# A decoder layer with sorted experts: four shared groups on each side of the routed experts, rows loaded by tile

**Trace summary.** One profiled execution on the slowest core, in us unless ns is written; L12 is line 12 of the kernel. 1 busy time (PEld: TensorE's weight loads), 2 busy tenths in 40 slices (PEclk: granted clock), 3 DMA queues, 4 the chain that ended last, 5 costly groups with the idle time before them and its releaser, 6 DMA issues.

```text
span 1336.9 us, 26588 instructions
## 1 busy us (share of the span) xinstructions
PE 1165.6 (87%) x8496; PEld 1023.2 (77%) x8497; DVE 695.9 (52%) x2067; ACT 456.8 (34%) x774; POOL 789.5 (59%) x583
## 2 busy tenths in 40 slices
PE   6875899999998999799857999999999996684876
PEld 5664899999998998577645888888888874574665
DVE  5882777768777776664311332233333244544634
ACT  3884333433333342321112333333333322212312
POOL 6899888886887862027794645865653045514300
PEclk9996999999999999699978999999999997887988
DMA  8896465564655642629866455554543255515312
GB/s 288 272 294 178 95 196 161 149 201 136 164 162 172 160 134 102 240 94 336 317 233 254 153 170 187 204 198 163 195 166 110 95 183 164 163 58 180 87 54 57
DMA packets 100424, 231.35 MB, mean 173 GB/s; under 512 B 10896, under 2 KB 10896, under 8 KB 97792
## 3 DMA queue, kind: packets, MB, share of 16 engines
q1 hardware_dynamic: 87520, 168.60, 41.0%
q0 software_dynamic: 12832, 61.88, 13.5%
HBM read 143.50 MB, written 86.93 MB: 172 GB/s over the span
## 4 chain that ended last, share of the span: by engine, by line
PE 66%; POOL 13%; issue 7%; DMA 6%; DVE 5%; ACT 2%; SPq 1%; POOLq 0%; DVEq 0%; ACTq 0%
PE ps L755 24%; PE ps L627 19%; PE ps L641 5%; POOL sorted_rows L1443 5%; PE ps L705 4%; POOL o_g L1493 4%; PE ps L692 3%; PE ps L745 3%; DMA m_x<-x_rows 2%; PE ps L585 2%; PE ps L614 2%; POOL a_diag L1363 2%; POOL n_rstd L1374 1%; PE ps L737 1%; DMA e_x<-sorted_rows 1%
## 5 line engine op out<-in xcount | busy, mean ns | idle before, releaser
L627 PE MATMUL ps<-c_kvh,c_gh 128*128 128x256 f32 (+1 forms) x640 | 201.6, 315 | 9.6 <-DVE c_za L1067 9.5
L755 PE MATMUL ps<-e_ws,e_xTh 128*128 x632 | 206.2, 408 | 2.0 <-DVE e_xTl L1037 1.2
L1410 POOL TENSOR_TENSOR c_kvl<-c_kv,c_kvh 128x2304 fp32r<-128x2304 f32 x32 | 165.4, 5167 | 71.7 <-ACT c_kvh L833 69.9
L627 PE MATMUL ps<-c_kvh,c_gl 128*128 128x256 f32 (+1 forms) x640 | 190.8, 298 | 0.0
L627 PE MATMUL ps<-c_kvl,c_gh 128*128 128x256 f32 (+1 forms) x640 | 190.6, 298 | 0.0
L1456 POOL TENSOR_TENSOR e_ws<-e_w,one 128x3072 fp32r<-128x3072 f32 x17 | 90.1, 5302 | 126.8 <-PE ps L755 126.5
L692 PE MATMUL ps<-m_xTh,e_ws 128*128 128x512 f32 x512 | 161.1, 393 | 3.0 <-DVE m_xTl L1037 3.0
L755 PEld LDWEIGHTS ps<-e_ws,e_xTh 128*128 128x128 f32 x632 | 114.8, 192 | 23.7 <-issue 2.8
L627 PEld LDWEIGHTS ps<-c_kvh,c_gh 128*128 128x128 f32 x640 | 122.5, 191 | 12.2 <-DVE c_za L1067 6.5
L1037 DVE TENSOR_TENSOR e_xTl<-ps,e_xTh 128x512 fp32r<-128x512 f32 x79 | 54.7, 692 | 145.7 <-ACT e_xTh L929 145.5
L1048 DVE TENSOR_TENSOR c_zb<-ps,c_qT 128x160 f32<-128x160 f32 (+2 forms) x384 | 70.5, 239 | 113.3 <-PE ps L627 89.3
(11 more groups left out here) (169 smaller groups left out, 2444.5 us busy)
## 6 DMA issues: line engine op xcount, KB each, us to landing
e_w<-in_weights POOLq DMA_DIRECT2D x18, 1536.0 KB, 7.2
sorted_rows<-zeros SPq DMA_DIRECT2D x16, 1280.0 KB, 8.3
e_x<-sorted_rows SPq DMA_DIRECT2D x79, 256.0 KB, 2.7
sorted_results<-m_x SPq DMA_DIRECT2D x79, 256.0 KB, 2.0
c_kT<-in_ctx SPq DMA_DIRECT2D x32, 384.0 KB, 7.3
a_xT<-in_x_segments_columns SPq DMA_DIRECT2D x32, 256.0 KB, 4.3
a_x<-in_x_segments SPq DMA_DIRECT2D x32, 256.0 KB
x_reversed<-a_x SPq DMA_DIRECT2D x64, 128.0 KB, 3.5
```

The source lines that it names most:

```text
L627: last = nc.tensor.matmul(acc, a[:, u % 4, g], b[:, u % 2, m, lo:hi], start=(n == 0), stop=(n == 3 * (NC - c) - 1))
L755: last = nc.tensor.matmul(bank, a[:, c * P:(c + 1) * P], b, start=(n == 0), stop=(n == 3 * rows - 1))
L1410: nc.gpsimd.tensor_tensor(c_kvl[:, u % 2], c_kv[:, u % 2], c_kvh[:, u % 2].bitcast(F32), ALU.subtract).then_inc(c_kvld, 1)
```

**Starting point.**

| | before |
|---|---|
| median of 3 runs | 1343.63 us (1337.91 to 1346.91) |
| the profiled execution: time, span | 1338.52 us, 1336.9 us |
| granted TensorE clock, mean | 0.941 |
| TensorE (PE) busy | 1165.6 us, 87% |
| GpSimd (POOL) busy | 789.5 us, 59% |
| VectorE (DVE) busy | 695.9 us, 52% |
| ScalarE (ACT) busy | 456.8 us, 34% |
| DMA | 231.35 MB, 173 GB/s mean |
| first expert products (L755) | 684.65 us from the start |
| end of the expert products | about 1077.7 us |

**Task.**

```python
def ffn(x, router_w, router_bias, Wu, Wg, Wd, Su, Sg, Sd):
    flat = x.reshape(-1, 512)
    logits = flat @ router_w.T
    scores = softmax(logits)
    _, topk_idx = top_k(logits + router_bias, 2)          # 2 of 16 experts
    topk_scores = take_along_axis(scores, topk_idx, -1)
    topk_scores = topk_scores / topk_scores.sum(-1, keepdims=True)
    combine = einsum('nk,nke->ne', topk_scores, one_hot(topk_idx, 16))
    out = 0
    for e in range(16):                                   # 512 -> 256 -> 512
        out += combine[:, e:e+1] * ((silu(flat @ Wu[e]) * (flat @ Wg[e])) @ Wd[e])
    out += silu(flat @ Su[0]) * (flat @ Sg[0]) @ Sd[0]    # shared, 512 -> 512 -> 512
    return out
x = layernorm(x + ffn(x))
```

**Change tried.** Four groups run before the experts and four behind. The 16 early tiles are finished four to a group, in the last group too. Late rows are normalised by ScalarE between the splits of the next group's columns, during the down products of their own group, and not in the next group's up and gate steps. SyncE loads `m_x` tile by tile, each as soon as the row that stood there is normalised. On VectorE the first gathered result is added between the hidden product and its low part. The bases and the first late group, which were loaded in one go at the start of the experts, are loaded one tile for each of the first 12 expert tiles, and the first 20 expert tiles are unrolled for SyncE. The experts' results use the other half of `m_x`.

```diff
--- before.py
+++ after.py
@@ -29,12 +29,12 @@
     eng.sem_inc(passed, 1)
 
 
-def pipelined(eng, n, ring, steps):
+def pipelined(eng, n, ring, steps, unrolled=0):
 
 
 
     deepest = max(lag for _, lag in steps)
-    first = max(1, -(-deepest // ring))
+    first = max(1, -(-deepest // ring), unrolled)
     for k in range(first * ring):
         for step, lag in steps:
             if k >= lag:
@@ -87,32 +87,30 @@
     assert weights.shape == (E + 2, P, WS) and 2 * WC == 2 * NC + SC
 
 
-    BEFORE = 3
+    BEFORE = 4
     AFTER = GROUPS - BEFORE
     EARLY = BEFORE * GT
-    PER = -(-EARLY // (AFTER - 1))
+    PER = EARLY // 4
     assert PER <= SC
 
     def early_tile(k, j):
 
         i = (k - 1) * PER + j
-        return i if j < PER and k < AFTER and i < EARLY else None
+        return i if j < PER and i < EARLY else None
 
     def late_tile(k, j):
         return (BEFORE + k - 1) * GT + j
 
-    gathered, judged, finished = [], [], []
+    def early_tiles(k):
+        return [early_tile(k, j) for j in range(SC) if early_tile(k, j) is not None]
+
+    gathered, finished = [], []
     for k in range(1, AFTER + 1):
         for j in range(SC):
             gathered += [late_tile(k, j)] + ([early_tile(k, j)] if early_tile(k, j) is not None else [])
-        judged += [early_tile(k, j) for j in range(SC) if early_tile(k, j) is not None]
-        judged += [late_tile(k, j) for j in range(GT)]
-        for j in range(SC):
-            finished += [late_tile(k - 1, j)] if k > 1 else []
-            finished += [early_tile(k, j - 1)] if j and early_tile(k, j - 1) is not None else []
-        finished += [early_tile(k, SC - 1)] if early_tile(k, SC - 1) is not None else []
-    finished += [late_tile(AFTER, j) for j in range(GT)]
-    assert sorted(gathered) == sorted(judged) == sorted(finished) == list(range(NT))
+        finished += early_tiles(k) + [late_tile(k, j) for j in range(GT)]
+    judged = finished
+    assert sorted(gathered) == sorted(finished) == list(range(NT))
 
     x_rows = x.rearrange("b n d -> (b n) d")
     x1r = nc.dram_tensor("x1_reversed", (B * N, D), F32).ap()
@@ -256,7 +254,7 @@
         l_scope.close()
 
         assert GT == XR
-        e_y = m_x[:, 0]
+        e_y = m_x[:, (BEFORE + 1) % 2]
         e_h = m_h[:, :, 0:F]
         e_hTh, e_hTl = m_hTh[:, 0:2, 0:F], m_hTl[:, 0:2, 0:F]
 
@@ -462,8 +460,13 @@
             def group_rows(rows, g):
                 return rows[g * GT * P:(g + 1) * GT * P].rearrange("(j p) d -> p j d", p=P)
 
+            def load_tile(t):
+                g, j = t // GT, t % GT
+                sp.dma_start(m_x[:, g % 2, j], x2r[t * P:(t + 1) * P]).then_inc(m_xs[g % 2], 16)
+
             def load_group(g):
-                sp.dma_start(m_x[:, g % 2], group_rows(x2r, g)).then_inc(m_xs[g % 2], 16)
+                for j in range(GT):
+                    load_tile(g * GT + j)
 
             def store_group(g):
                 sp.wait_ge(m_ad, (g + 1) * GT)
@@ -511,24 +514,23 @@
                 if isinstance(t, int) and t == 0:
                     for g in range(BEFORE - 2, BEFORE):
                         sp.wait_ge(m_sto[g % 2], (g // 2 + 1) * 16)
-                    for i in range(OR):
-                        load_base(i)
-                    if BEFORE % 2:
-                        load_group(BEFORE)
-
-            pipelined(sp, NX, XR, [(load_sorted, 0), (store_sorted, 5), (load_bases, 6)])
+                if isinstance(t, int) and t < OR:
+                    load_base(t)
+                elif isinstance(t, int) and t < OR + GT:
+                    load_tile(BEFORE * GT + t - OR)
+
+            pipelined(sp, NX, XR, [(load_sorted, 0), (store_sorted, 5), (load_bases, 8)], unrolled=5)
             for u in range(XR):
                 sp.wait_ge(e_sto[u], 16 * len(range(u, NX, XR)))
-            for g in range(BEFORE + BEFORE % 2, BEFORE + 2):
-                load_group(g)
+            load_group(BEFORE + 1)
             for n, t in enumerate(finished):
                 sp.wait_ge(o_ym, n + 1)
                 sp.dma_start(rows_of_head(out.rearrange("b n d -> (b n) d"), t), o_y[:, n % OR]
                              ).then_inc(o_sto[n % OR], 16)
                 if t + OR < EARLY:
                     load_base(t + OR)
-                if t >= EARLY and t % GT == GT - 1 and t // GT + 2 < GROUPS:
-                    load_group(t // GT + 2)
+                if t >= EARLY and t + 2 * GT < NT:
+                    load_tile(t + 2 * GT)
             for u in range(OR):
                 sp.wait_ge(o_sto[u], 16 * NT // OR)
 
@@ -669,7 +671,7 @@
 
             def tile_T(g, j):
                 if j == 0:
-                    pe.wait_ge(m_xs[g % 2], (g // 2 + 1) * 16)
+                    pe.wait_ge(m_xs[g % 2], (g // 2 + 1) * 16 * GT)
                     wait(pe, m_ug, g * SC)
                 wait(pe, m_xTld, g * GT + (j - 1))
                 for c in range(NC):
@@ -887,12 +889,15 @@
                     nc.scalar.activation(e_ws[:, at + 2 * WS + piece:at + 3 * WS], e_w[:, 1, piece:WS], ACT.Copy
                                          ).then_inc(m_wh, 1)
 
+            def tile_high(g, j):
+                act.wait_ge(m_xT, g * GT + (j + 1))
+                nc.scalar.activation(m_xTh[:, :, j * P:(j + 1) * P],
+                                     ps[:, j % 2, :].rearrange("p (c t) -> p c t", c=NC), ACT.Copy
+                                     ).then_inc(m_xThd, 1)
+
             def group_high(g):
                 for j in range(GT):
-                    act.wait_ge(m_xT, g * GT + (j + 1))
-                    nc.scalar.activation(m_xTh[:, :, j * P:(j + 1) * P],
-                                         ps[:, j % 2, :].rearrange("p (c t) -> p c t", c=NC), ACT.Copy
-                                         ).then_inc(m_xThd, 1)
+                    tile_high(g, j)
 
             def silu(g, j):
                 act.wait_ge(m_ug, g * SC + (j + 1))
@@ -946,8 +951,8 @@
             def copy_result(t, u, r):
                 if isinstance(t, int) and t == 0:
                     for g in range(BEFORE - 2, BEFORE):
-                        if g % 2 == 0:
-                            act.wait_ge(m_sto[0], (g // 2 + 1) * 16)
+                        if g % 2 == (BEFORE + 1) % 2:
+                            act.wait_ge(m_sto[g % 2], (g // 2 + 1) * 16)
                 act.wait_ge(e_yp, t + 1)
                 wait(act, e_sto[u], r * 16)
                 nc.scalar.activation(e_y[:, u], ps[:, 6 + u % 2, :], ACT.Copy).then_inc(e_yc, 1)
@@ -968,18 +973,21 @@
             act.wait_ge(e_hT, NX)
             act.wait_ge(e_yp, NX)
             for k in range(1, AFTER + 1):
+                g = BEFORE + k - 1
                 for j in range(SC):
-                    silu(BEFORE + k - 1, j)
-                    if k > 1:
-                        normalise_out(late_tile(k - 1, j))
+                    silu(g, j)
                     if j and early_tile(k, j - 1) is not None:
                         normalise_out(early_tile(k, j - 1))
                 if early_tile(k, SC - 1) is not None:
                     normalise_out(early_tile(k, SC - 1))
-                if k < AFTER:
-                    group_high(BEFORE + k)
-            for j in range(GT):
-                normalise_out(late_tile(AFTER, j))
+                for j in range(GT):
+                    if k < AFTER:
+                        if j == 0:
+                            tile_high(g + 1, 0)
+                            tile_high(g + 1, 1)
+                        if j < GT - 2:
+                            tile_high(g + 1, j + 2)
+                    normalise_out(late_tile(k, j))
 
 
         @block.vector
@@ -1215,13 +1223,19 @@
                 low(m_xTl[:, :, cols], ps[:, j % 2, :].rearrange("p (c t) -> p c t", c=NC),
                     m_xTh[:, :, cols]).then_inc(m_xTld, 1)
 
-            def hidden(g, j):
+            def hidden_product(g, j):
                 dve.wait_ge(m_sd, g * SC + (j + 1))
                 nc.vector.tensor_tensor(m_h[:, j % 2], m_h[:, j % 2], ps[:, 5 + 2 * (j % 2), :], ALU.mult
                                         ).then_inc(m_hd, 1)
+
+            def group_hidden_low(g, j):
                 dve.wait_ge(m_hh, g * SC + (j + 1))
                 nc.vector.tensor_tensor(m_hTl[:, j], m_h[:, j % 2], m_hTh[:, j].bitcast(F32), ALU.subtract
                                         ).then_inc(m_hl, 1)
+
+            def hidden(g, j):
+                hidden_product(g, j)
+                group_hidden_low(g, j)
 
             def add_shared(g, j):
                 dve.wait_ge(m_y, g * GT + (j + 1))
@@ -1289,21 +1303,17 @@
             pipelined(dve, NX, XR, [(sorted_low, 0), (sorted_hidden, 1), (hidden_low, 2)])
 
 
-            def combine(tiles):
-
-                rows = [m_x[:, t // GT % 2, t % GT] if t >= EARLY else o_b[:, t % OR] for t in tiles]
-                for t, x in zip(tiles, rows):
-                    q = gathered.index(t)
+            def add_expert(t, k):
+
```

(19 more changed lines are left out.)

**Forecast.** TensorE was taken to bound the kernel, with holes. Terms -46 -7 -14 -8 +12 = -63 us on 1343.6 gave 1281 us, 8 in 10 between 1262 and 1303; faster by over 1% 0.94.

**Effect.** The kernel now needs 3.1% less time.

| | before | after |
|---|---|---|
| median | 1344.79 us (4 runs, 1337.91 to 1346.91) | 1302.22 us (4 runs, 1300.68 to 1304.65) |
| ratio to before | | 0.9694, 95% interval 0.9654 to 0.9733 |
| profiled execution's span | 1336.9 us | 1301.8 us |
| first shared up and gate product | 551.25 us | 553.32 us |
| first expert product | 684.65 us | 713.16 us |

The change gained 42.6 us by the medians and 35.1 us between the two profiled executions; the one of before was among the fastest of its kernel. The parts of the last row but one are differences of the starts above them, and of the span. They show +26.4, -11.0 and -52.6 us, where the forecast had +22, -8 and, with the group that moved away, -77 us. The late part is where it missed most.

A forecast was written before the change was run, and what follows sets the result against it.

The forecast's parts named there:

- take off 46 us of waits for rows: Behind the experts: loads by tile, issued during the down products, bring rows early and remove all three waits, -46 us.
- 3 us more a group, for VectorE's extra tile: Last four groups: VectorE, with one more early tile each, takes 5.2 us a step against TensorE's 5.46; +12 us in all.
- The waits ahead of the three idles in the first late group: First late group: TensorE's waits for gathered results, the largest 5.35 us, were to stay.
- 7 us of slow clock given back: Behind the experts: the granted clock falls around the waits for rows; without them about 7 us come back.
- the moved group is worth 14 us: Fourth group before the experts: they start about 22 us later, one 36 us group behind them goes, net -14 us.
- the wait of 17.8 us for sorted rows: Before the experts: TensorE idles 17.8 us for rows being sorted; a fourth group of about 36 us fills it.
- the experts start 22 us later: Before the experts: the added fourth group, filling the 17.8 us idle, delays their start by about 22 us.
- The delay of the sorting: Before the experts: staging waits behind group 1, delaying the sorting by some 12 us, hidden under the extra group.
- the spread loads give back 8 us: In the experts: base and group loads spread one a tile remove a hole of 7.9 us, about -8 us.
- The way to the other side: Late groups keep 15 us holes as VectorE and gathers lag; fourth early group lost to its row load; 1360 us; slower 0.02.

**Why the direction was right and the size wrong.**

**What gained, and what the loss was.** The kernel went from 1344.79 to 1302.22 us (ratio 0.9694), above all because TensorE no longer waits behind the experts for the rows of a next group: 46.4 us of such waits before, none after. The forecast was 1281 us, 21 less. Most of what is missing lies behind the experts, where the traces show a part shorter by 52.6 us and the forecast had 77. TensorE's waits for VectorE there rose from 16.7 to 43.9 us, by 27, and the forecast had 12. Nearly all of the rise is an idle of about 10 us in each of the first three late groups (9.89, 10.59 and 10.58 us; before, 3.75 us stood at the first of these places and nothing at the other two). ScalarE, whose instructions run in the order written, waits for the scales of the fourth early tile before it copies the high parts of the next group. GpSimd makes those scales behind its gathers. With that one normalising moved behind the three copies, and nothing else, the three idles fell to 3.63, 4.30 and 4.30 us and the time to 1284.11 us (ratio 0.9564). The other 9 us or so of the 24 missing behind the experts are in TensorE's busy time, which fell by 33.9 us where the forecast had 43 (36 for the group and 7 for the clock).

**Step "take off 46 us of waits for rows": right in the sum, half right in the reason.** The waits are gone. The forecast put it down to loads by tile that are issued in the down products. The part that counts is that the rows are normalised there: with the four loads issued together behind the last normalising, no wait came back and the time was 1301.88 us. With loads by tile in the kernel before and the normalising left where it was, the waits fell only from 46.4 to 36.5 us and the time by 0.6%.

**Step "3 us more a group, for VectorE's extra tile": the step that failed, in its size and in its engine.** I had summed VectorE's instructions, 5.2 us against 5.46 of TensorE's, and that sum held: in one step they ran from 1175.47 to 1180.80 us, 5.3 us, and behind the last step VectorE was done at 1187.45 us and then stood idle for 7.62. What I had not summed was GpSimd: four gathers and a pair of scales take some 6.7 us a step (6.68 between the scales at 1179.71 and at 1186.39, 6.3 to 7.0 for the steps of that group), more than TensorE's 5.46, so over four steps with an early tile in each it falls behind by about 5 us, by an estimate from these two numbers, and the scales come last in each step. Nor had I followed ScalarE's order across the border of the groups: with three early tiles to a group there is no normalising of a fourth between the last silu and the next high part; with four there is. In place of the 12 us that I had added stood 27. The waits ahead of the three idles in the first late group, which the forecast had left as they were, did stay: 7.4 us (1.85 and 5.55) where 9.5 had been (4.16 and 5.35). Making the scales ahead of the gathers gave 10 us of the late part back (1292.69 us), and left idles of 9.4 to 9.9 us before the transposes: GpSimd's step is still longer than TensorE's, at 6.6 to 7.0 us. Idles of 3.6 to 4.3 us remain with ScalarE's order mended; there ScalarE stands at the third early tile's scales, and no run took that wait away or mended both orders at once.

**Step "7 us of slow clock given back": wrong.** Over the whole part behind the experts the granted clock was 0.85 before the change and 0.85 after it. TensorE was idle there for 28% of the time before and for 26% after: other holes, the same clock. With ScalarE's order mended it was idle for 18%, and the clock was 0.88.

**Step "the moved group is worth 14 us": wrong as the kernel stands, half right once ScalarE's order is mended.** With three groups in front and the rest of the change kept, the kernel took 1293.59 us (ratio 0.9655, interval 0.9627 to 0.9683, against 0.9654 to 0.9733 for the changed kernel): a tie by the timings, and a span 10.6 us shorter by the traces. The fourth group costs 26.4 us in front and saves 15.9 behind, since its fourth early tile brings the holes of 10 us; with three early tiles to a group they are 4.24. With the one normalising moved it saves 33.9 behind, so the move is then worth 7 to 8 us between the stages of the traces, about half of the 14. The forecast's mechanism, that the extra group fills the wait of 17.8 us for sorted rows, is what the trace shows; the wait is back, at 18.02 us, when the group is moved back.

**Step "the experts start 22 us later": 26.4, for a reason not foreseen.** The extra group runs while GpSimd splits the second expert's weights. Two of VectorE's subtractions then took 6.51 and 5.79 us instead of 0.69, and TensorE waited 1.82 and 6.12 us for them. With the split held back the experts started at 700.34 instead of 713.16 us, the time was 1292.23 us (ratio 0.9637), and the extra group cost 15.3 us in front instead of 26.4. So the 22 us were near the measured number by two errors against each other: the group itself cost less than that, and this meeting of two engines, worth 11 us, was not in the sum. The delay of the sorting stayed hidden, as forecast.

**Step "the spread loads give back 8 us": right**, with 11.0 us in the expert part, of which 8.5 are idle time of TensorE. The hole of 7.93 us behind the loads issued in one go is gone, and the kernel with three groups in front keeps that gain (387.7 us for that part). No run put these loads back alone.

**The way to the other side** that I named was that VectorE and the gathers fall behind, that each late group keeps a hole of 15 us and that the fourth early group is lost to its own row load, for about 1360 us. Half of its first part came true: the gathers' engine, GpSimd, did fall behind, and the hole was some 10 us in the first three groups and none in the last, which has no next group. VectorE was not full, and the fourth early group did not wait for its rows. Its 1360 us do not follow from its items either: without the 63 us the time would be 1344.

**What to carry to other kernels.**

When a change puts one more item into each turn of a loop, sum the turn of every engine against the bottleneck's, not only of the one that seems busiest; here GpSimd, with some 6.7 us against 5.46, was the one over. Then walk each in-order queue across the border between two turns: what stands directly ahead of the first thing that the bottleneck will need next, and whom does that wait for? An output step (normalise, store) that nobody waits for belongs behind the copies that feed TensorE.

When two measures serve one wait (an earlier release of the buffer, finer loads into it), take each away by itself; here the waits stayed away without the finer loads.

**What the runs showed of the hardware.**

Two of VectorE's instructions that read two operands from SBUF, the low parts of the hidden values in the fourth early group, lasted until a GpSimd instruction that splits weights in SBUF had ended. They took 6.51 and 5.79 us and ended at 691.63 and 698.72 us; GpSimd's two ended at 691.07 and 698.17. The instruction between them (`m_h` times a PSUM operand) took 0.67 us while GpSimd's 7.02 us one ran. With GpSimd's split held until these instructions were over, all 32 of that line took 0.69 to 0.70 us. The Trainium skill, "SBUF — State Buffer", section "Who interferes with whom", says that a VectorE instruction with two SBUF inputs contends with a GpSimd instruction that reads SBUF, that the lock on the shared ports is exclusive and the order of issue decides who blocks, and that a VectorE instruction with at most one SBUF input does not contend, outside the 2-port modes. The trace agrees on the blocking, for nearly the whole length of GpSimd's instruction, and on the instruction between. The order of issue does not show in it: the record of the 6.51 us instruction begins at 685.12, 0.64 us ahead of the record of the GpSimd instruction it waited for. Whether a record can begin before the operands are read, no run here settles.
